# Returned expert rows summed in PSUM, and stores and weight loads in longer runs, in a mixture-of-experts kernel

### Which function is being tuned?

```python
x = x + xattn(layernorm(x), ctx_2048)
xf = layernorm(x).reshape(1024, 256)
scores = sigmoid(xf @ gate_w.T)                  # 64 experts, the best 8 by group and bias
cw = weights_of_the_chosen_8(scores)             # (1024, 64), zero elsewhere
y = 0
for Wg, Wu, Wd, w in experts:                    # 64 of them, inner width 176
    y = y + (silu(xf @ Wg.T) * (xf @ Wu.T)) @ Wd.T * w[:, None]
out = x + y + (silu(xf @ shared_gate.T) * (xf @ shared_up.T)) @ shared_down.T
```

### What was edited?

- The running sum of the tail is kept in four PSUM banks (SUMS): ACT copies fin there once the loop is through, VectorE adds planes to it in quarters, in place, and the last plane's addition writes fin in SBUF.
- TensorE adds the first three planes behind the loop by products with the identity, in the other four banks; ACT copies their sum to SBUF, and VectorE adds it as one plane. VectorE's order is planes 3, 4, 5, the early sum, plane 6, plane 7.
- A quad of y is stored so that each partition writes one run of four rows (4 KB) instead of four runs of 1 KB; VectorE turns the return indices accordingly, in five more operations.
- The down weights come from the host as 96 partitions (88 and 8 of padding) of one 2 KB run, instead of 88 of two 1 KB runs.

```diff
-    I = w_down.shape[1]
-    GU = 2 * I
+    GU = w_gu.shape[2] // (H // 128)
+    I = GU // 2
+    DP = w_down.shape[1]
...
-        d_ring = sb("d_ring", [I0, R, 2, H])
+        d_ring = sb("d_ring", [DP, R, 2, H])
...
+        early_sum = xfT[:, :, :].rearrange("p k t -> p (k t)")
...
+        SUMS = XT + IT
+        EARLY = GB + OB
+        EARLY_RANKS = 3
...
         def load_down(eng, e, r):
-            eng.dma_start(d_ring[:, r, :, :], w_down[bass.ds(e, 1), :, :].rearrange("a (s p) h -> p (a s) h", p=I0)).then_inc(d_in[r], 16)
+            eng.dma_start(d_ring[:, r, :, :].rearrange("p s h -> p (s h)"), w_down[bass.ds(e, 1), :, :].rearrange("a p n -> (a p) n")).then_inc(d_in[r], 16)
...
-                act.dma_start(ys[bass.ds(quad * QROWS, QROWS), :].rearrange("(r p) h -> p r h", p=P),
-                              y[:, half, :, :].rearrange("p a r h -> p (a r) h")).then_inc(y_st, 16)
+                act.dma_start(ys[bass.ds(quad * QROWS, QROWS), :].rearrange("(p r) h -> p (r h)", p=P),
+                              y[:, half, :, :].rearrange("p a r h -> p (a r h)")).then_inc(y_st, 16)
...
             store_quad(quads, bass.ds((quads + 1) % 2, 1))
+            act.wait_ge(sh_fin, C)
+            act.wait_ge(rT_ok, quads * R + 2)
+            act.wait_ge(out_ps, quads * R)
+            for a in range(LAST):
+                act.activation(SUMS[a][:, :], fin[:, a * CL:(a + 1) * CL, :].rearrange("p c h -> p (c h)"), ACT.Copy).then_inc(base_ok, 1)
+            for a in range(LAST):
+                act.wait_ge(early_ps, a + 1)
+                act.activation(early_sum[:, a * CL * H:(a + 1) * CL * H], EARLY[a][:, :], ACT.Copy).then_inc(early_ok, 1)
...
-            v.tensor_scalar(yidx[:, :, :], yos8[:, :, :], QROWS - 1.0, None, ALU.add).then_inc(home_ok, 1)
+            step(v.tensor_scalar(yidx[:, :, :], yos8[:, :, :], QROWS - 1.0, None, ALU.add))
+            settle()
+            step(v.tensor_scalar(in_slot[:, :, :], yidx[:, :, :], P - 1, 2, ALU.bitwise_and, ALU.logical_shift_left))
+            step(v.tensor_scalar(of_quad[:, :, :], yidx[:, :, :], 7, R - 1, ALU.logical_shift_right, ALU.bitwise_and))
+            step(v.tensor_scalar(yidx[:, :, :], yidx[:, :, :], 9, 9, ALU.logical_shift_right, ALU.logical_shift_left))
+            settle()
+            step(v.tensor_tensor(in_slot[:, :, :], in_slot[:, :, :], of_quad[:, :, :], ALU.bitwise_or))
+            settle()
+            v.tensor_tensor(yidx[:, :, :], yidx[:, :, :], in_slot[:, :, :], ALU.bitwise_or).then_inc(home_ok, 1)
...
-            v.wait_ge(sh_fin, C)
-            for k in range(TOPK - 1):
-                v.wait_ge(back_in[k], C * 16)
-                step(v.tensor_tensor(fin[:, :, :], fin[:, :, :], back[k], ALU.add))
-                settle()
+            def summed(a):
+                return SUMS[a][:, :].rearrange("p (c h) -> p c h", c=CL)
+
+            planes = back[EARLY_RANKS:TOPK - 2] + [early_sum.rearrange("p (c h) -> p c h", c=C), back[TOPK - 2]]
+            for n, plane in enumerate(planes):
+                if n == len(planes) - 2:
+                    v.wait_ge(early_ok, LAST)
+                else:
+                    v.wait_ge(back_in[TOPK - 2 if n == len(planes) - 1 else EARLY_RANKS + n], C * 16)
+                for a in range(LAST):
+                    if n == 0:
+                        v.wait_ge(base_ok, a + 1)
+                    else:
+                        v.wait_ge(dve, made_by[0] - (LAST - 1))
+                    step(v.tensor_tensor(summed(a), summed(a), plane[:, a * CL:(a + 1) * CL, :], ALU.add))
+            settle()
             for a in range(LAST):
                 cs = slice(a * CL, (a + 1) * CL)
                 v.wait_ge(final_in[a], CL * 16)
-                v.tensor_tensor(fin[:, cs, :], fin[:, cs, :], back[TOPK - 1][:, cs, :], ALU.add).then_inc(y_sum, 1)
+                v.tensor_tensor(fin[:, cs, :], summed(a), back[TOPK - 1][:, cs, :], ALU.add).then_inc(y_sum, 1)
...
             loop_over_quads(pe, quads, quad)
+            pe.wait_ge(y_ok, quads * R + 1)
+            pe.wait_ge(inter_ok, quads * R + 1)
+            for k in range(EARLY_RANKS):
+                pe.wait_ge(back_in[k], C * 16)
+            for a in range(LAST):
+                for k in range(EARLY_RANKS):
+                    ins = pe.matmul(EARLY[a][:, :], ident[:, :], back[k][:, a * CL:(a + 1) * CL, :].rearrange("p c h -> p (c h)"),
+                                    start=(k == 0), stop=(k == EARLY_RANKS - 1))
+                ins.then_inc(early_ps, 1)
...
+    def down_rows(w):
+
+        halves = w.transpose(0, 2, 1).reshape(e, 2, i // 2, h).transpose(0, 2, 1, 3).reshape(e, i // 2, 2 * h)
+        return np.pad(halves, ((0, 0), (0, -(i // 2) % 16), (0, 0)))
```

More of the change, by code:

```diff
@@ L168, in xattn_moe_kernel @@
         yidx = sb("yidx", [P, C, 8], i32)
+        in_slot = sb("in_slot", [P, C, 8], i32)
+        of_quad = sb("of_quad", [P, C, 8], i32)
+        assert (P, R) == (128, 4)
         slot_ge = sb("slot_ge", [E, COLS])
@@ L247, in xattn_moe_kernel @@
         top_ps, max_ok, max_ps, ranks_ok = (sem(n) for n in ("top_ps", "max_ok", "max_ps", "ranks_ok"))
-        y_sum, done = sem("y_sum"), sem("done")
+        early_ps, early_ok = sem("early_ps"), sem("early_ok")
+        base_ok, y_sum, done = sem("base_ok"), sem("y_sum"), sem("done")
         block = ctx.enter_context(nc.Block())
@@ L1180, in quad @@
                     for s in range(2):
-                        ins = pe.matmul(OB[b][:, 0:H], iT[:, b, s, :], d_ring[:, place, s, :], start=(s == 0), stop=(s == 1))
+                        ins = pe.matmul(OB[b][:, 0:H], iT[:, b, s, :], d_ring[0:I0, place, s, :], start=(s == 0), stop=(s == 1))
                     ins.then_inc(out_ps, 1)
             loop_over_quads(pe, quads, quad)
+            pe.wait_ge(y_ok, quads * R + 1)
[7 more added lines that the diff above has]
+                ins.then_inc(early_ps, 1)
 def kernel(x, ctx_2048, L0_ffn_gate_w, L0_ffn_e_bias, L0_ffn_gate_proj, L0_ffn_up_proj, L0_ffn_down_proj,
@@ L1217 @@
         "w_gu": np.stack([gate_up(g, u) for g, u in zip(arr(L0_ffn_gate_proj), arr(L0_ffn_up_proj))]),
-        "w_down": down.transpose(0, 2, 1),
+        "w_down": down_rows(down),
         "ws_gu": by_half(np.concatenate([arr(L0_ffn_shared_gate_w), arr(L0_ffn_shared_up_w)])),
```

### Where does the old version spend its time?

The page is one execution under the profiler, slowest core; times in us unless marked ns, Lnnn a source line. Parts: engine busy times, 40 slices in busy tenths (PEclk is TensorE's granted clock), DMA queues, the critical chain, the costliest instruction groups (busy, mean ns, idle before and its releaser), DMA issues.

```text
span 359.1 us, 8226 instructions
## 1 busy us (share of the span) xinstructions
PE 263.8 (73%) x1441; PEld 212.2 (59%) x1442; DVE 269.4 (75%) x654; ACT 168.7 (47%) x407; POOL 165.0 (46%) x163
## 2 busy tenths in 40 slices
PE   0101459967993999999999999989899999983000
PEld 0000246443473888887878888878787878872000
DVE  5799779986643678777678788878787788877952
ACT  1071423510012566666666666667576767752000
POOL 5006420224777777776232211605421411778882
PEclk9999999986797899999999999999999999998555
DMA  7999980001496778789888888989988888996134
GB/s 223 404 428 426 426 347 2 1 0 55 143 332 216 236 238 284 225 309 278 269 252 251 277 271 256 270 269 281 293 240 273 263 255 249 291 274 206 58 100 135
DMA packets 49243, 86.25 MB, mean 240 GB/s; under 512 B 5676, under 2 KB 38220, under 8 KB 47180
## 3 DMA queue, kind: packets, MB, share of 16 engines
q1 hardware_dynamic: 18652, 41.10, 33.4%
q10 hardware_dynamic: 24432, 26.12, 23.5%
q0 software_dynamic: 6144, 18.88, 15.8%
HBM read 46.07 MB, written 40.01 MB: 240 GB/s over the span
## 4 chain that ended last, share of the span: by engine, by line
PE 47%; DMA 16%; issue 8%; ACTq 4%; DVE 4%; POOLq 4%; POOL 3%; ACT 2%; DVEq 0%
PE bank L1142 15%; DMA rows<-xs 13%; PE bank L1181 13%; PE bank L1043 7%; PE bank L1167 4%; PE bank L1136 4%; POOLq L507 2%; ACTq L316 2%; PE bank L1028 2%; DMA ys<-y 2%; POOL xw L511 1%; POOLq L63 1%; DMA xw<-ys,yidx 1%; ACT early_t L622 1%; POOL late L511 1%
## 5 line engine op out<-in xcount | busy, mean ns | idle before, releaser
L1181 PE MATMUL bank<-d_ring,early_c 88*128 x336 | 89.6, 389 | 0.5 <-issue 0.2
L324 DVE TENSOR_TENSOR gu_lo<-early_c,gu_hi 128x704 fp32r<-128x704 f32 x87 | 77.0, 885 | 1.4 <-ACT gu_hi L320 0.6
L495 POOL DMA_INDIRECT xs<-xw,sidx x64 | 65.3, 1020 | 27.5 <-issue 26.9
L320 ACT ACTIVATE gu_hi<-early_c 128x704 fp32r x87 | 68.0, 782 | 6.1 <-issue 6.1
L1181 PEld LDWEIGHTS bank<-d_ring,early_c 88*128 88x128 f32 x336 | 57.8, 190 | 11.9 <-issue 5.5
L969 DVE TENSOR_SCALAR y<-bank,rows 128x256 f32<-128x256 f32 x84 | 40.6, 483 | 29.1 <-PE bank L1181 27.6
L1142 PE MATMUL bank<-gu_hi,r_hi 128*128 128x352 f32 x170 | 62.2, 366 | 0.0
L1142 PE MATMUL bank<-gu_hi,r_lo 128*128 128x352 f32 x170 | 55.3, 325 | 0.0
L1142 PE MATMUL bank<-gu_lo,r_hi 128*128 128x352 f32 x170 | 55.0, 323 | 0.0
L511 POOL DMA_INDIRECT early<-ys,yidx x24 | 27.2, 1133 | 59.5 <-DMA ys<-y 54.4
L612 ACT ACTIVATE early_c<-bank 88x256 f32<-88x256 f32 x84 | 32.0, 381 | 42.3 <-PE bank L1167 36.3
(11 more groups left out here) (218 smaller groups left out, 307.3 us busy)
## 6 DMA issues: line engine op xcount, KB each, us to landing
ys<-late SPq DMA_DIRECT2D x16, 1024.0 KB, 23.6
rows<-xs ACTq DMA_DIRECT2D x89, 160.0 KB
early_c<-w_gu SPq DMA_DIRECT2D x37, 352.0 KB, 4.3
ys<-y ACTq DMA_DIRECT2D x22, 512.0 KB
d_ring<-w_down SPq DMA_DIRECT2D x36, 176.0 KB
xc<-x SPq DMA_DIRECT2D x2, 512.0 KB, 4.0
xc<-ctx_kn SPq DMA_DIRECT2D x1, 1024.0 KB, 9.3
xs<-xw,sidx POOLq DMA_INDIRECT x64
```

The costliest lines, as they stand in the source:

```text
L320: act.activation(gu_hi[:, b:b + 1, :], gu_ring[:, bass.ds(nth % R, 1), :], ACT.Copy).then_inc(ghi_ok, 1)
L324: v.tensor_tensor(gu_lo[:, b:b + 1, :], gu_ring[:, bass.ds(nth % R, 1), :], gu_hi[:, b:b + 1, :].bitcast(fp32), ALU.subtract).then_inc(glo ...
L495: pool.indirect_dma_start(out=xs, out_offset=bass.IndirectOffsetOnAxis(ap=sidx[:, c, at:at + 1], axis=0), in_=xw[:, c, :], in_offset=None, ...
L1181: ins = pe.matmul(OB[b][:, 0:H], iT[:, b, s, :], d_ring[:, place, s, :], start=(s == 0), stop=(s == 1))
```

### What were the times without the change?

| | before |
|---|---|
| median of 3 runs | 359.09 us (358.49 to 363.53) |
| the profiled execution: its time, its span | 360.83 us, 359.1 us |
| busy TensorE / VectorE / ACT / GpSimd | 263.8 / 269.4 / 168.7 / 165.0 us |
| mean granted TensorE clock | 0.931 of full speed |
| DMA | 86.25 MB in 49243 packets, 240 GB/s over the span |

### What was predicted before the run?

It took the loop, where TensorE waits for rows from DRAM, and the tail, where VectorE's additions hold GpSimd's last gathers, to bound the kernel. Sum: 359.1 - 7 (tail) - 3 (loop) = 349 us, range 343 to 355.

### What happened to the run time?

New time over old: 0.9716, so faster.

| | before | after |
|---|---|---|
| median in the first comparison | 360.3 us | 350.44 us (349.49 to 351.34) |
| ratio to the kernel before, 95% interval | | 0.9716 [0.9634, 0.9798] |
| span of the profiled execution | 359.1 us | 349.2 us |
| last scaling of y starts (the loop's end) | 326.58 us | 323.31 us |
| from there to the end of the span (the tail) | 32.5 us | 25.9 us |

Faster by 2.8%. Of the 9.9 us between the two spans, 326.58 - 323.31 = 3.3 us lie before the end of the loop and 6.6 us behind it.

What follows compares the result with a forecast made beforehand.

Steps and rivals of the forecast that it cites:

- The first step: Tail: with the running sum in PSUM, seven gathers slowed to 2.32 us run at 1.31 us: minus 7 us.
- the second: Loop over quads: stores of 4 KB runs shorten TensorE's waits for rows: minus 3 us.
- quarter additions still held them: Tail: the case that additions of a quarter plane still hold gathers; about half of the 7 us would be lost.
- The loop's 3 us: Loop: packets per quad fall from 512 to 128, giving back a third of TensorE's 10.5 us wait: minus 3 us.
- The early sum: Behind the loop: TensorE's sum is ready near 339 us, before VectorE's additions of planes 3 to 5 are through.
- the bound of 12.5 us: Behind the loop: TensorE's twelve matmuls of 512 columns take about 12.5 us at most.
- the prediction's way to slower: Behind the loop: TensorE's clock falls, the early sum comes near 349 us, time 362 us; chance of slower 0.04.
- The index operations: Return index: extra integer operations cost under 1 us and lie beside the wait for the first rows.

### Why was the prediction right, and where it was not?

The prediction was 349 us, as 7 us from gathers that are no longer held plus 3 us from a loop that waits less. The measured medians were 350.44 us beside 360.3 us and, in a second comparison, 350.64 us beside 359.18 us. The first step held, the second did not. That the sum still came within 2 us is in part luck: the new tail without the longer runs gained 5.75 us by its median and 0.024 x 358.88 = 8.6 us by its ratio, and the 3.3 us by which the loop ended earlier in the first trace lie within a scatter of 4 us: over eight traces the last scaling of y started at 326.58, 323.89 and 326.82 us with the old runs, and at 323.31, 326.32, 327.31, 324.25 and 324.31 us with the longer ones.

**The main cause: VectorE's additions no longer hold GpSimd's last gathers.** Before, seven additions of 2.31 us with both operands in SBUF ran while GpSimd issued its last gathers, and a gather that started under one came out after it: 2.02 us instead of 1.01 us, 7.9 us more than 1.01 us each over the tail. After the change every gather behind the loop takes 1.01 to 1.02 us, the train of the last sixteen gathers takes 19.8 us instead of 27.6 us, and the tail from the last scaling of y to the end fell from 32.5 to 25.9 us. The new tail alone, with the old stores and weights, measured 353.13 us beside 358.88 us, 0.976 [0.9714, 0.9807].

The Trainium skill, "SBUF — State Buffer", section "Who interferes with whom", states that a VectorE instruction with two SBUF inputs contends with a GpSimd instruction that reads SBUF, and that one with at most one such input, outside the two-port modes, does not. The traces agree: 2.02 us under additions of two SBUF planes, 1.01 us under additions with one operand in PSUM.

**Two parts of the change free the gathers.** The prediction said that if quarter additions still held them, about half the gain would be lost. Nothing was lost, since with one operand in PSUM they held none. With the same quarters summed in SBUF, gathers under additions took 1.50 us, the held time was 2.5 us, and the kernel took 355.02 us beside 358.88 us, 0.9867 [0.9816, 0.9919]. So by held time, one trace each, shorter and fewer additions give 7.9 - 2.5 = 5.4 us and PSUM the last 2.5 us. This split holds for that order only: whole planes added in PSUM, and whether the 5.4 us come from shorter or from fewer additions, were not tried.

**The loop's 3 us was the step that failed.** The prediction took back a third of the 10.5 us for which TensorE's weight loads wait for rows. The first trace after seemed to confirm it: 7.4 us of such waits, and a loop that ended 3.3 us earlier. But the longer runs alone measured 357.78 us beside 358.88 us, 0.9978 [0.9936, 1.0019]. Over eight traces the waits for rows (138 to 320 us) were 10.5, 7.8 and 10.8 us with the old runs and 7.4, 12.9, 10.6, 6.3 and 11.3 us with the longer ones, 9.7 us on average in both. Nor was the loop shorter: from TensorE's first turning of rows to the last scaling of y it took 217.3, 215.1 and 216.8 us with the old runs and 214.3, 220.0, 217.6, 216.0 and 218.7 us with the longer ones. What the longer runs did do is free DMA time: ACT's queue took 22.3% of 349.2 us = 77.9 us of each of the sixteen engines' time in the mean, instead of 24.1% of 349.4 us = 84.2 us with the new tail alone. No shorter loop came of it. Behind the loop an effect is not excluded: the whole change and the new tail alone, side by side, gave ratios of 0.9825 and 0.9832 but medians of 350.64 and 352.55 us. The cause of the scatter between traces stays open.

**The early sum fitted, with less room than the prediction gave it.** TensorE's sum of the first three planes was forecast to be ready near 339 us, before VectorE is through with planes 3 to 5. The twelve products took 10.54 us in four of the five traces that have them, a little under the bound of 12.5 us. But VectorE was through with those planes at 333.8 us, its quarter additions taking 0.62 us where the prediction had 0.7 us and a later start, and waited 2.19 us for the sum. In the fifth trace, of the same kernel, the granted clock averaged 0.66 of 2.4 GHz in the 5 us in which the products began, they took 12.23 us, and the chain that ended last ran through them. So the prediction's way to slower, TensorE's clock falling behind the loop, does occur, but it delayed the sum by 1.7 us and not by the 10 us it was given, and the span of that trace was 349.2 us as in the first. The sum by TensorE is not a proven gain: without it the kernel took 351.44 us beside 358.88 us, 0.9783 [0.9702, 0.9865], within the noise of the whole change; there VectorE's 28 additions and the last four followed each other without a gap to 346.83 us and set the end.

**The index operations** cost nothing that shows: they ran from 94.84 to 95.76 us, while VectorE's next work waited until 97.40 us for ACT.

### What carries over to other kernels?

Where GpSimd issues indirect transfers at the end of a chain, look at the duration of each issue beside VectorE's timeline: if it stretches to the step of VectorE's additions, put one operand of the additions into PSUM, before adding engines to the sum. Shorter and fewer additions in SBUF helped here too, but left part of the hold. A wait total of one trace that moves by a few microseconds needs several traces, or the part alone, before it is called an effect. When one chain of a tail is shortened, others stand close behind it: here the gathers, TensorE's sums and VectorE's additions each ended last in some trace, with spans of 349.2 to 349.9 us.

### What did the runs show of the hardware?

A gather is held only when it starts under a VectorE operation on two SBUF operands. Before the change one gather started at 328.23 us, VectorE's first addition at 328.90 us, and the gather still took 1.01 us; the next, started at 329.55 us, took 2.53 us and ended 0.87 us after the first addition did (328.90 + 2.31 = 331.21 us):

```profile
328.23 1.01 POOL L511 DMA_INDIRECT s_int<-ys,yidx  x1 [0.30 <-issue]
329.55 2.53 POOL L511 DMA_INDIRECT s_int<-ys,yidx  x1 [0.30 <-issue]
```

All 512 gathers of the eight traces fit this. The 109 that took more than 1.1 us all started under a VectorE addition or subtraction of two SBUF operands and ended 0.85 to 0.93 us after it did; the 315 that started under none took at most 1.05 us. The other 88 started within 0.06 us of the operation's start or within its last 0.2 us, and took at most 1.08 us.

Most of the held gathers lie in the loop, and the change leaves them there: VectorE's subtraction of two SBUF operands that prepares the next weights takes 0.88 us and holds gathers in the kernel after too, as in these two lines of its timeline. What that costs was not tried.

```profile
318.82 0.88 DVE L333 TENSOR_TENSOR gu_lo<-early_c,gu_hi 128x704 fp32r<-128x704 f32 x1
319.05 1.53 POOL L520 DMA_INDIRECT late<-ys,yidx  x1 [0.30 <-DMA ys<-y]
```
